# First stage of a fused attention and FFN kernel: V groups 0 and 1 in a new order, more tiles transposed by DMA

### What does this kernel compute?

```python
x = x + layernorm(attention(layernorm(x)))   # 16 heads of 128, causal, with biases
x = x + layernorm(ffn(layernorm(x)))         # int8 per-token quantization, 2048 x 2048
# attention:
q, k, v = (einsum("btc,hcd->bhtd", x, W) + b for W, b in ((Wq, bq), (Wk, bk), (Wv, bv)))
y = softmax(q @ k.T * scale + causal) @ v
return y.reshape(B, T, H * D) @ Wo + bo
```

### Which lines change?

V groups 0 and 1 are computed for the first eight tiles, group after group, and from tile 8 on both groups tile by tile. `BY_DMA` falls from 18 to 8, so ten more tiles on each core are transposed by DMA. The first pieces of the weights are loaded one place sooner among the tiles of `x`, and the pieces of group 1 right behind tile 7. The stores of V, the casts and the normalization are put into the matching order on each engine. On the even cores the K and Q jobs of a head stand in another order, with `("q", 1)` sooner. The exponentials wait for the stores of V at steps 14 and 15 in place of step 0.

```diff
...
 YB = 3
-V2_AT = 17
-BY_DMA = 18
+BY_DMA = 8
 FEW = 4
...
         order = []
-        for t in range(self.NK):
-            order.append(("v", 0, t))
-            if t >= V2_AT:
-                order.append(("v", 1, t))
-        order += [("v", 1, t) for t in range(V2_AT)]
+        order += [("v", g, t) for g in range(2) for t in range(BY_DMA)]
+        order += [("v", g, t) for t in range(BY_DMA, self.NK) for g in range(2)]
         order += [("kq", 0, j) for j in range(self.NJ)]
...
     Plan(list(range(21)), EVEN, EVEN,
-         [("q", 0), ("k", 5), ("k", 4), ("k", 3), ("q", 5), ("q", 4), ("q", 3),
-          ("k", 0), ("k", 1), ("k", 2), ("q", 1), ("q", 2)],
+         [("q", 0), ("k", 5), ("k", 4), ("k", 3), ("q", 5), ("q", 4), ("q", 3), ("q", 1),
+          ("k", 0), ("k", 1), ("k", 2), ("q", 2)],
          [[5, 4, 3], [0, 1, 2]], [(1, 0), (18, 28), (24, 30)], 3),
...
+            load_wv(0, 3)
             load_x(4)
-            load_wv(0, 3)
+            load_bv(0)
             load_x(5)
-            load_bv(0)
             load_x(6)
-            for t in range(NK):
-                if BY_DMA <= t + 2 < NK:
-                    transpose_x(t + 2)
-                if t + 7 < NK:
-                    load_x(t + 7)
-                if t in (5, 8, 11, 14):
-                    load_wv(1, (t - 5) // 3)
-                if t < V2_AT:
-                    store_v(sp, w, pl, 0, t)
-                if t in (13, 15, 16):
-                    load_bv({13: 1, 15: 2, 16: 3}[t])
-                if t == 17:
+            load_x(7)
+            for k in range(4):
+                load_wv(1, k)
+            for t in range(3):
+                store_v(sp, w, pl, 0, t)
+                load_x(t + 8)
+            store_v(sp, w, pl, 0, 3)
+            load_bv(1)
+            store_v(sp, w, pl, 0, 4)
+            load_x(11)
+            for t in range(5, BY_DMA):
+                store_v(sp, w, pl, 0, t)
+            for t in range(BY_DMA, NK):
+                transpose_x(t)
+                if t + 4 < NK:
+                    load_x(t + 4)
+                if t in (12, 13):
+                    load_bv(t - 10)
+                if t == 14:
                     sp.dma_start(out=tri[:, :], in_=masks_in[:, 128:256]
...
                     sp.dma_start(out=bqk[:, :], in_=bqk_cols).then_inc(S["const_in"], 16)
-            for t in range(V2_AT):
-                store_v(sp, w, pl, 1, t)
             for g in range(2, NG):
...
             sp.dma_start(out=ident[:, :], in_=masks_in[:, 0:128]).then_inc(S["id_in"], 16)
+            load_wv(0)
             load_x(1)
-            load_wv(0)
+            load_wv(1)
             load_x(2)
-            load_wv(1)
+            load_wv(2)
             load_x(3)
-            load_wv(2)
...
+            cast(0, 0)
             normalize(0)
-            cast(0, 0)
             normalize(1)
...
                 normalize(t)
-                if t in (10, 13, 16, 19):
-                    cast(1, (t - 10) // 3)
+                if t in (6, 7):
+                    cast(1, 2 * t - 12)
+                    cast(1, 2 * t - 11)
             w.wait_ge("ln_a", pl.NK)
...
             v_part(0, 3, 3)
-            for t in range(FEW, NK):
+            for t in range(FEW, BY_DMA):
                 v_part(0, t, 0)
...
                 v_part(0, t, 3)
-                if t >= V2_AT:
-                    v_job(1, t)
-            for t in range(V2_AT):
+            for t in range(BY_DMA):
+                v_job(1, t)
+            for t in range(BY_DMA, NK):
+                v_job(0, t)
                 v_job(1, t)
...
             normalize(0)
-            for t in range(NK):
-                for u in (2 * t, 2 * t + 1) if t < BY_DMA else ():
+            for t in range(BY_DMA):
+                for u in (2 * t, 2 * t + 1):
                     w.wait_ge("tp_mm", u + 1)
...
                     deviation_a(t + 1)
+                if t + 1 < BY_DMA:
+                    normalize(t + 1)
+                if FEW <= t < BY_DMA - 2:
+                    deviation_a(t + 2)
+            deviation_a(BY_DMA)
+            for t in range(BY_DMA, NK):
+                normalize(t)
                 if t + 1 < NK:
-                    normalize(t + 1)
-                if FEW <= t < NK - 2:
-                    deviation_a(t + 2)
-                if t >= V2_AT + 2:
-                    store_v(a, w, pl, 0, t - 2)
-                if t >= V2_AT + 3:
-                    store_v(a, w, pl, 1, t - 3)
-
-            store_v(a, w, pl, 1, NK - 3)
-            for t in (NK - 2, NK - 1):
+                    deviation_a(t + 1)
+                if t == 8:
+                    store_v(a, w, pl, 1, 0)
+                elif t < 12:
+                    store_v(a, w, pl, 1, 2 * t - 17)
+                    store_v(a, w, pl, 1, 2 * t - 16)
+                else:
+                    store_v(a, w, pl, 1, t - 5)
+                    store_v(a, w, pl, 0, t - 4)
+            store_v(a, w, pl, 1, NK - 5)
+            for t in range(NK - 4, NK):
                 store_v(a, w, pl, 0, t)
...
                 w.wait_ge("s_mm", s + 1)
-                if s < RP:
+                if s in (14, 15):
                     for r in range(4):
                         w.wait_ge("vs%d" % r, 16 * len(range(r, NG * NK, 4)))
-                else:
-                    r = s - RP
-                    w.wait_ge("pv_mm", r + 1)
+                if s >= RP:
+                    w.wait_ge("pv_mm", s - RP + 1)
                 k = (h % 2) * NC + c
...
                 x_end(t)
+            x_begin(FEW + 1)
             v_out(0, 0)
-            x_begin(FEW + 1)
             x_end(FEW + 1)
             v_out(0, 1)
+            x_begin(FEW + 2)
             v_out(0, 2)
-            x_begin(FEW + 2)
             x_end(FEW + 2)
...
             x_begin(FEW + 3)
-            for t in range(FEW, NK):
+            v_out(0, 4)
+            x_end(FEW + 3)
+            for t in range(5, BY_DMA):
+                v_out(0, t)
+            x_begin(BY_DMA)
+            for t in range(BY_DMA):
+                v_out(1, t)
+                if t % 2 == 0:
+                    x_end(BY_DMA + t // 2)
+                    x_begin(BY_DMA + 1 + t // 2)
+            for t in range(BY_DMA, NK):
                 v_out(0, t)
                 if t + 4 < NK:
-                    x_begin(t + 4)
-                if t + 3 < NK:
-                    x_end(t + 3)
-                if t >= V2_AT:
-                    v_out(1, t)
+                    x_end(t + 4)
+                if t + 5 < NK:
+                    x_begin(t + 5)
+                v_out(1, t)
             w.wait_ge("const_in", 32)
...
             w.wait_ge("tp_mm", 2 * BY_DMA)
-            for t in range(V2_AT):
-                v_out(1, t)
             for j in range(NJ):
```

### What did one profiled run look like?

How to read it: one execution, slowest core, us unless ns; L and a number is a source line. 1 busy time by engine, 2 the same in 40 slices (tenths; PEclk the granted TensorE clock), 3 DMA queues, 4 the chain that set the end, 5 groups by cost and what they waited for, 6 DMA issues and landing times.

```text
span 1983.2 us, 37815 instructions; the slowest of 8 cores (1974.2 to 1983.2 us)
## 1 busy us (share of the span) xinstructions
PE 1924.1 (97%) x12416; PEld 1037.2 (52%) x12416; DVE 1030.0 (52%) x2276; ACT 895.3 (45%) x1315; POOL 364.2 (18%) x490
## 2 busy tenths in 40 slices
PE   5899999999999999999999999999999999999997
PEld 2444444455666566655665566655544444444443
DVE  4831421144444444444444444443677877777777
ACT  4620000066666666666666666667522222222222
POOL 3320100001110111001110111021023333323334
PEclk9999999999999999999999999999999999999999
DMA  9892221202211222022202221197634443343432
GB/s 293 279 204 67 51 59 54 67 13 48 48 32 25 48 48 49 9 50 48 48 14 44 48 48 34 23 155 204 219 95 128 122 122 98 105 128 118 126 86 85
DMA packets 215173, 175.63 MB, mean 89 GB/s; under 512 B 186176, under 2 KB 196928, under 8 KB 205120
## 3 DMA queue, kind: packets, MB, share of 16 engines
q1 hardware_dynamic: 204752, 132.75, 24.2%
q0 software_dynamic: 8784, 38.80, 9.5%
q10 hardware_dynamic: 1440, 1.57, 0.3%
HBM read 130.63 MB, written 44.04 MB: 88 GB/s over the span
## 4 chain that ended last, share of the span: by engine, by line
PE 81%; DVE 5%; issue 4%; POOL 4%; DMA 3%; ACT 2%; SPq 1%; DVEq 0%; POOLq 0%; ACTq 0%
PE ps L803 26%; PE ps L954 12%; PE ps L970 12%; PE ps L784 11%; PE ps L838 9%; PE ps L858 9%; POOL pw L645 2%; DMA xin<-x_seq 1%; DVE bn L1169 1%; DMA bvb<-bv_b 1%; PE ps L874 1%; POOL negb L650 1%; PE ps L819 1%; POOL bt L640 1%; DMA xT<-xln 1%
## 5 line engine op out<-in xcount | busy, mean ns | idle before, releaser
L1038 ACT ACTIVATE P<-ps,negb 128x512 bf16<-128x512 f32 (+2 forms) x1104 | 677.9, 618 | 337.6 <-PE ps L838 294.3
L803 PE MATMUL ps<-xT,wqk 128*128 128x512 bf16 (+1 forms) x3072 | 753.1, 353 | 0.0
L858 PEld LDWEIGHTS ps<-v_sb,P 128*128 128x128 bf16 x3696 | 294.1, 98 | 200.4 <-issue 6.9
L838 PE MATMUL ps<-kq 128*128 128x512 bf16 (+2 forms) x1104 | 380.6, 345 | 12.6 <-ACT P L1038 12.3
L858 PE MATMUL ps<-v_sb,P 128*128 128x130 bf16 x3696 | 390.4, 220 | 0.0
L803 PEld LDWEIGHTS ps<-xT,wqk 128*128 128x128 bf16 x3072 | 297.2, 98 | 176.3 <-issue 1.6
L784 PE MATMUL ps<-wv,xT 128*128 128x512 bf16 x1344 | 298.1, 382 | 8.8 <-ACT xT L1004 4.1
L970 PE MATMUL ps<-xT,qx 128*128 128x512 bf16 x1344 | 293.2, 379 | 0.0
L954 PE MATMUL ps<-xT,yj 128*128 128x512 bf16 x1216 | 265.6, 379 | 0.5 <-DVE x L1389 0.5
L1206 DVE TENSOR_SCALAR kq<-ps,bqk 128x384 bf16<-128x384 f32 (+1 forms) x192 | 130.8, 681 | 255.9 <-PE ps L803 255.2
L784 PEld LDWEIGHTS ps<-wv,xT 128*128 128x128 bf16 x1344 | 131.2, 99 | 167.5 <-issue 17.2
(11 more groups left out here) (77 smaller groups left out, 1248.1 us busy)
## 6 DMA issues: line engine op xcount, KB each, us to landing
xin<-x_seq SPq DMA_DIRECT2D x21, 1024.0 KB, 9.0
x<-x_seq SPq DMA_DIRECT2D x21, 1024.0 KB, 5.2
out<-x SPq DMA_DIRECT2D x20, 1024.0 KB, 3.9
v_sb<-v_g SPq DMA_DIRECT2D x16, 672.0 KB, 5.3
v_g<-vst SPq DMA_DIRECT2D x76, 128.0 KB, 1.8
stage<-wv_p SPq DMA_DIRECT2D x8, 1024.0 KB, 12.4
wqk<-wq_p POOLq DMA_DIRECT2D x16, 512.0 KB, 7.0
wqk<-wk_p POOLq DMA_DIRECT2D x16, 512.0 KB, 9.2
```

The lines of the kernel that those rows point to most:

```text
L803: mm = pe.matmul(ps[:, JOB + job % 2, 0:n * 128], wqk[p][:, 0 if kind == "q" else 1, kc, :], xt_cols(pl, a, n, kc), start=(kc == 0), stop= ...
L838: pe.matmul(ps[:, S_BANK + s % 2, q0 * 128:n * 128], k_cols(pl, h, kt, 1), q_cols(pl, h, a + q0, n - q0), start=True, stop=True).then_inc( ...
L858: mm = pe.matmul(ps[:, Y_BANK + u % YB, (t - t0) * VW:(t - t0 + 1) * VW], P[:, s % RP, t * 128:(t + 1) * 128], v_sb[h % 2][:, kt, :], star ...
L1038: a.activation(P[:, s % RP, q0 * 128:m], ps[:, S_BANK + s % 2, q0 * 128:m], AF.Exp, bias=negb[:, k:k + 1], scale=SCALE).then_inc(S["exp_ok ...
```

### What were the times without the change?

| what | us |
|---|---|
| median of 3 runs | 2003.64 |
| lowest and highest run | 1987.43, 2335.62 |
| the profiled execution's own time | 1984.82 |
| its span (slowest core, core 0) | 1983.2 |
| span of core 1 (an odd core) | 1978.7 |
| TensorE busy in the span | 1924.1 |
| core 0: first K matmul of head 0 (end of V groups 0 and 1) | 202.26 |
| core 1: the same | 281.18 |

### Faster or slower?

Slower: a run takes 3.2% more time than it did.

| | before | changed kernel |
|---|---|---|
| median, us | 1995.54 | 2055.89 |
| lowest to highest of 4 runs, us | 1985.71 to 2335.62 | 2054.48 to 2265.73 |
| ratio, 95% interval | 1 | 1.0317 (1.0235 to 1.0399) |
| span of core 0 (even) | 1983.2 | 2054.2 |
| span of core 1 (odd) | 1978.7 | 1955.1 |

What follows compares the result with a forecast made beforehand. TensorE was taken to bound the kernel nearly everywhere. Transposes (8.9 us), first-stage idle and clock (some 6 us) and earlier exponentials (3 us) summed to 18 us off 1986 us, giving 1968 us, range 1953 to 1990 us.

Steps and rivals of the forecast that it cites:

- the new order of the K and Q jobs: Even cores' K and Q jobs in the heads: the prediction counted their new order as nothing.
- The strongest way to a slower kernel: First stage: DMA transposes slow to 9.5 us a tile, kernel 44 us slower, near 2030 us; slower by over 2%: 0.04.
- the supply: First stage: DMA transposes, one every 6.67 us before, must keep up with TensorE's 6.9 us per tile.
- the lead of eight V jobs: First stage: eight jobs of group 1, 27.6 us of TensorE work, give the DMA transposes a lead.
- The terms of the first stage: TensorE's transposes, idle time and clock, plus the wait of the first exponentials for V's stores: 18 us in sum.
- Transposes: First stage: ten tiles' transposes leave TensorE on every core, at 0.89 us a tile, saving 8.9 us.
- idle time: First stage, slowest core, 100 to 140 us: TensorE's idle stretches of 3.1 and 1.5 us should go.
- clock: First stage, second stretch within 100 to 140 us: granted clock of 0.92 cost about 1.6 us, counted as gain.
- the earlier exponentials: 300 to 400 us: of 3.9 us idle, first exponentials awaiting V's last stores, 3 us saved by waits at steps 14 and 15.
- Odd cores were to gain at least as much: Odd cores, with more idle before, should gain at least as much as the 18 us summed.

### Why was the prediction wrong?

The prediction took 18 us off the time and gave 1968 us. One of its steps failed: it counted the new order of the K and Q jobs as nothing, and gave no reason. That order cost about 87 us in the heads of the even cores, and the even cores set the end. The kernel took 2055.89 us.

**The main cause.** An even core's queries are cut into six chunks, 0 to 5, and each chunk's exponentials need a bias. In the new order the query job of chunk 1 stands ahead of the last three key jobs. The maximum over a head's keys, which every bias needs, is therefore started at step 66 of the 69 steps of the head before, in place of step 61. GpSimd then makes the biases one after the other, each some 1.45 us behind the last, and chunk 1 comes fifth. At the start of a head the exponentials wait for the biases of chunk 0 (2.8 us in the head that begins at 510 us on core 0) and of chunk 1 (4.0 us), and TensorE waits for the exponentials because the scores have two buffers. With the old order put back and the rest of the change kept, the kernel took 1967.87 us (0.988 of the time before); with the new order alone put into the kernel before, it took 2078.45 us. With the new order kept and only chunk 1's bias made second, TensorE's waits for exponentials fell from 69.4 to 29.4 us and the kernel took 2012.72 us. With the key jobs further ahead no exponential waited for a bias, and the kernel took 1972.18 us.

**What the 87 us are made of.** From the first to the last exponential core 0 took 1102.2 us in place of 1015.1. TensorE's waits for exponentials rose from 12.3 to 69.4 us; 3.9 of the 12.3 are the wait for the very first exponential, nearly all of it ahead of this stretch, so within it the waits rose by some 60 us. Waits of the matmuls that take the exponentials up add 2.4 us (1.3 + 1.1). The rest is the clock. At the start of each of the 15 heads that follow another the granted clock was 0.50 for a while, 51.2 us together, which by estimate is 25.6 us lost; the stretch before had 6.8 us at 0.50, or 3.4 us lost. That is some 85 of the 87 us.

**The step that should have been made.** The trace of before had the warning. In twelve heads the exponentials waited 1.4 to 1.7 us for the bias of chunk 1, the fifth to be made, while that of chunk 0 was there 2.9 us ahead of its use (in the head that begins at 520 us). So the path from key maximum to bias to exponential had no slack left for chunk 1, and less than five steps of it for chunk 0. Five steps of about 0.92 us (1015.1 us over 1,104 steps) are 4.6 us, each time, in 15 heads; that is an estimate of 69 us before any clock loss, from rows that could be read beforehand. The rows that the prediction worked from are of the first stage and of the first exponentials, and none is of the start of a later head.

**The strongest way to a slower kernel.** The prediction named DMA transposes that slow to 9.5 us a tile. On core 1 they came every 6.91 us, TensorE's own pace, and on core 7 every 7.1 us with single distances up to 8.3 us; TensorE waited for none on any core. So the supply held; on core 7 it was a little behind that pace and drew on the lead of eight V jobs that the prediction had asked for.

**The terms of the first stage.** Transposes, idle time and clock were to give 15 us and the earlier exponentials 3 us. On core 0 the first K matmul came 13.2 us sooner and the first exponential 15.9 us sooner, so the second term is 2.7 us. Of the 13.2 us, 8.9 are busy time of TensorE (159.5 in place of 168.4 us up to that matmul), which is what the ten tiles' transposes were to save. The other 4.4 are idle time (29.4 in place of 33.7 us), against 4.6 forecast. The 1.6 us of the clock did not come: its mean up to there is 0.98 in both kernels, with the slow stretch at 60 to 80 us (0.83) in place of 120 to 140 us (0.92). Odd cores were to gain at least as much: the first K matmul of core 1 came 20.4 us sooner, and its span fell by 23.6 us. So these terms were right within 2 us. That the change without its new order took 1967.87 us, almost the 1968 forecast, is in part luck: core 0's span fell by 20.1 us there (1983.2 to 1963.1), and 3.6 of them came in the heads, where nothing had been forecast.

### What carries over to other kernels?

A job order that all heads share is no detail: for every job that moves, ask which chain starts at the end of the jobs behind it, and how much slack that chain has in the trace before. A chain of tiny instructions on GpSimd, which is busy for 18% of the span, set the pace here, since it is its length that counts and not its load, and the order in which it serves its consumers should be the order in which they need it. A short wait on TensorE, repeated in each head, can cost the half clock behind it besides the wait: on core 0 it did so at the start of 15 heads.

The Trainium skill, page "Perfetto Trace Analysis", section "Optimization Strategies", advises that when the matmul engine idles for others, the engines that block the critical path are the ones to work on. This case agrees: GpSimd, with 362.7 us busy in a span of 2054.2, was an engine that blocked, and with nothing but its order of service changed the kernel fell from 2055.89 to 2012.72 us.

### What did the runs show of the hardware that was not expected?

The granted clock fell to 0.50 of full speed, the 1.2 GHz level, after one idle stretch of only 1.81 us between dense matmuls, and stayed there for more than 3 us of full work (in the run with chunk 1's bias made second). It did not fall after every such wait: in the same run a wait of 1.82 us that ended at 508.66 us was followed by a stretch at 1.00, and of 15 head starts on core 0 nine had the fall. In the changed kernel, with waits of up to 3.3 us, all 15 had it. The clock cost nearly as much as the waits: against the kernel with the old order the heads of core 0 were 39.6 us longer (1051.1 - 1011.5) in the run with chunk 1's bias second, of which 20.7 us were waits (29.4 - 8.7) and by estimate 15.4 us the clock (half of 30.7 us at 0.50, against none). The Trainium skill, page "TensorE: Matmul & The Clock Gate", section "Part 1: The HAM clock gate", lists a half and a full level of the clock; the windows of 1 us with 0.50 and 1.00 agree.

A DMA transpose held SyncE's queue on core 1 for 6.02 and 6.24 us in the kernel before and for 1.77 and 1.90 us in the changed kernel, in the same stretch and at nearly the same pace of tiles (6.67 and 6.91 us). So the long time was not the transpose's own limit. Nor did the change do away with it: on core 7 of the changed kernel the queue was held for 7.55 and 6.58 us in that stretch. What holds it on one core and not on another is not shown.
